# Attention scores in a softmax row: products over 64 partitions, two heads per half, in alternating halves

## What was changed

`q_quads`, with one copy of the queries for each of the four heads of a group, becomes `q_pairs` with two copies: copy 0 keeps heads 0 and 2, copy 1 keeps heads 1 and 3. A score product takes only the 64 partitions of its head's half (heads 0 and 1: partitions 0 to 63; heads 2 and 3: 64 to 127), where one of the two heads is zero in the copy. The heads are now the innermost index of both kinds of product and go 0, 2, 1, 3 for the maxima and 2, 0, 3, 1 for the shifted scores. In a slot TensorE does the stages and the shift rows first; then an even slot issues the maximum product and the shifted-score product, an odd slot the two the other way round. So the halves alternate over the whole sequence of score products. GpSimd's copy is 1024 elements wide instead of 2048, four times a row.

```diff
-    put("quad_mask", p[:, None] // QR == np.arange(HJ)[None, :])
+    put("pair_mask", p[:, None] // QR % 2 == np.arange(2)[None, :])
...
-        q_quads = sb("q_quads", [P, HG, HJ, S], F32R)
+        q_pairs = sb("q_pairs", [P, HG, 2, S], F32R)
...
+        def max_head(a):
+            return a // (HJ * NT), a // HJ % NT, (0, 2, 1, 3)[a % HJ]
+        def exp_head(m):
+            return m // (HJ * NT), m // HJ % NT, (2, 0, 3, 1)[m % HJ]
...
-                        sp.dma_start(q_quads[r:r + 2, g, j, :].bitcast(F32),
+                        sp.dma_start(q_pairs[r:r + 2, g, j % 2, :].bitcast(F32),
...
-                nc.gpsimd.tensor_tensor(q_quads[:, g], kq_parts[:, 2 * g + 1, :].bitcast(F32).unsqueeze(1)
-                                        .broadcast_to([P, HJ, S]),
-                                        const("quad_mask").unsqueeze(2).broadcast_to([P, HJ, S]), ALU.mult)\
-                    .then_inc(quads_ready, 1)
+                nc.gpsimd.tensor_tensor(q_pairs[:, g], kq_parts[:, 2 * g + 1, :].bitcast(F32).unsqueeze(1)
+                                        .broadcast_to([P, 2, S]),
+                                        const("pair_mask").unsqueeze(2).broadcast_to([P, 2, S]), ALU.mult)\
+                    .then_inc(pairs_ready, 1)
...
-            def k_part(g):
-                return kq_parts[:, 2 * g, :]
+            def key_rows(g, j):
+                return kq_parts[2 * QR * (j // 2):2 * QR * (j // 2 + 1), 2 * g, :]
+            def query_rows(g, j):
+                return q_pairs[2 * QR * (j // 2):2 * QR * (j // 2 + 1), g, j % 2, :]
...
-                g, j, t = a // (HJ * NT), a // NT % HJ, a % NT
+                g, t, j = max_head(a)
...
-                mm(bank[:, a % 2, :], tile(q_quads[:, g, j], t), k_part(g), start=True, stop=True)\
+                mm(bank[:, a % 2, :], tile(query_rows(g, j), t), key_rows(g, j), start=True, stop=True)\
                     .then_inc(max_mm, 1)
...
-                g, t, j = m // (NT * HJ), m // HJ % NT, m % HJ
+                g, t, j = exp_head(m)
...
-                mm(bank[:, 2 + m % 2, :], tile(k_part(g), t), q_quads[:, g, j],
+                mm(bank[:, 2 + m % 2, :], tile(key_rows(g, j), t), query_rows(g, j),
                    start=True, stop=True).then_inc(s2_mm, 1)
...
                     row, a = max_tile(i, following, s)
-                    if row is not None:
-                        max_scores(row, a, has_ahead)
                     for stage in stages:
                         stage.go_on(s)
+                    if i is not None and s % 16 == SHIFT % 16 and SHIFT <= s < SHIFT + 16 * HG:
+                        shift_rows(i, (s - SHIFT) // 16, has_next)
+                    if row is not None and s % 2 == 0:
+                        max_scores(row, a, has_ahead)
+                    if i is not None and 0 <= s - LAG_S2 < NQ:
+                        shifted_scores(i, s - LAG_S2)
+                    if row is not None and s % 2 == 1:
+                        max_scores(row, a, has_ahead)
                     if i is None:
                         continue
-                    if s % 16 == SHIFT % 16 and SHIFT <= s < SHIFT + 16 * HG:
-                        shift_rows(i, (s - SHIFT) // 16, has_next)
-                    if 0 <= s - LAG_S2 < NQ:
-                        shifted_scores(i, s - LAG_S2)
```

More of the change, by code:

```diff
@@ L100 @@
 for _name, _n in (("ident", P), ("causal", P), ("blockdiag", P), ("half_mask", HEADS // 2), ("cos", 4 * HD),
-                  ("sin", 4 * HD), ("k_sel", 3), ("q_sel", 3), ("quad_mask", HJ), ("rank", E), ("ones", P),
+                  ("sin", 4 * HD), ("k_sel", 3), ("q_sel", 3), ("pair_mask", 2), ("rank", E), ("ones", P),
                   ("tile_starts", TILES), ("slot_tiles", SLOT_TILES), ("upto", E * E), ("tokens", TILES),
@@ L332, in build @@
         parts_ready = sem("parts_ready")
-        quads_ready = sem("quads_ready")
+        pairs_ready = sem("pairs_ready")
         max_mm = sem("max_mm")
@@ L561, in modulate, with query_pairs @@
                     .then_inc(h_ready, 1)
-            def query_quads(row, g):
+            def query_pairs(row, g):
                 pool.wait_ge(parts_ready, row * 2 * HG + 2 * g + 2)
-                nc.gpsimd.tensor_tensor(q_quads[:, g], kq_parts[:, 2 * g + 1, :].bitcast(F32).unsqueeze(1)
-                                        .broadcast_to([P, HJ, S]),
-                                        const("quad_mask").unsqueeze(2).broadcast_to([P, HJ, S]), ALU.mult)\
-                    .then_inc(quads_ready, 1)
+                nc.gpsimd.tensor_tensor(q_pairs[:, g], kq_parts[:, 2 * g + 1, :].bitcast(F32).unsqueeze(1)
+                                        .broadcast_to([P, 2, S]),
+                                        const("pair_mask").unsqueeze(2).broadcast_to([P, 2, S]), ALU.mult)\
+                    .then_inc(pairs_ready, 1)
             def cross(row):
@@ L618, in softmax_row @@
                 if after is not None:
-                    query_quads(after, 0)
-                    query_quads(after, 1)
+                    query_pairs(after, 0)
+                    query_pairs(after, 1)
                 if ahead is not None:
@@ L623, in softmax_row @@
                 if after is not None:
-                    query_quads(after, 2)
+                    query_pairs(after, 2)
                 if ahead is not None:
@@ L628, in softmax_row @@
                 if after is not None:
-                    query_quads(after, 3)
+                    query_pairs(after, 3)
             rsqrt(var_ready, rstd_ready, 1)
@@ L755, in softmax_row @@
                     if 0 <= m < NQ:
-                        w, j = divmod(m, HJ)
+                        w, j = m // HJ, exp_head(m)[2]
                         act.wait_ge(s2_mm, i * NQ + m + 1)
-                        if j == 0 and w >= EXP_RING:
+                        if m % HJ == 0 and w >= EXP_RING:
                             act.wait_ge(pv_mm, i * HG * NT + w + 1 - EXP_RING)
@@ L1004, in finish @@
                 mm(bank[:, 4, 2 * P:2 * P + NT * E], const("ones"), flat, start=True, stop=True).then_inc(counted, 1)
-            def k_part(g):
-                return kq_parts[:, 2 * g, :]
+            def key_rows(g, j):
+                return kq_parts[2 * QR * (j // 2):2 * QR * (j // 2 + 1), 2 * g, :]
+            def query_rows(g, j):
+                return q_pairs[2 * QR * (j // 2):2 * QR * (j // 2 + 1), g, j % 2, :]
             def max_scores(i, a, has_next):
-                g, j, t = a // (HJ * NT), a // NT % HJ, a % NT
-                if j == t == 0:
-                    pe.wait_ge(quads_ready, i * HG + g + 1)
+                g, t, j = max_head(a)
+                if a % (HJ * NT) == 0:
+                    pe.wait_ge(pairs_ready, i * HG + g + 1)
                 if a >= 2:
```

## The computation

```python
h = _layernorm(x, axis=-1) * (1 + cb) + sb
x = x + gb * _L0_ffn_ref(h, ...)

def _msa(x, w_qkv, w_proj):                       # b = 8, n = 512, H = 16, DK = 8
    b, n, d = x.shape
    qkv = (x @ w_qkv).reshape(b, n, 3, H, DK)
    q = qkv[:, :, 0].transpose(0, 2, 1, 3)
    k = qkv[:, :, 1].transpose(0, 2, 1, 3)
    v = qkv[:, :, 2].transpose(0, 2, 1, 3)
    attn = jnp.einsum('bhnd,bhmd->bhnm', q, k) * (1.0 / np.sqrt(DK))
    attn = jax.nn.softmax(attn, axis=-1)
    y = jnp.einsum('bhnm,bhmd->bhnd', attn, v)
    y = y.transpose(0, 2, 1, 3).reshape(b, n, d)
    return y @ w_proj
```

## The kernel as it stood

| | |
|---|---|
| median of 3 runs | 1079.31 us (1079.25 to 1082.32) |
| profiled execution, its time / its span | 1082.48 us / 1080.4 us |
| granted TensorE clock, mean | 0.939 of full speed |
| busy, TensorE matmul / weight load | 894.5 us (83%) / 474.3 us (44%) |
| busy, VectorE / ScalarE / GpSimd | 707.9 us (66%) / 485.8 us (45%) / 372.2 us (34%) |
| the chain that ended last | PE 42%, DVE 22%, issue 21%, POOL 9%, ACT 4% |
| largest lines of the chain | negmax L1426 9%; L837 6%; L1020 6%; L1060 6%; L949 5%; L1045 5% |
| maximum products L1020 | 512, mean 479 ns |
| shifted-score products L1045 | 512, mean 483 ns |
| maxima L1426 on VectorE | 512, mean 683 ns |
| exponentials L760 on ScalarE | 512, mean 597 ns |

### One profiled run, no edit

One profiled execution on the slowest core, in us unless ns is written; L12 is line 12 of the kernel. 1 busy time (PEld: TensorE's weight loads), 2 busy tenths in 40 slices (PEclk: granted clock), 3 DMA queues, 4 the chain that ended last, 5 costly groups with the idle time before them and its releaser, 6 DMA issues.

```text
span 1080.4 us, 16980 instructions
## 1 busy us (share of the span) xinstructions
PE 894.5 (83%) x5122; PEld 474.3 (44%) x5123; DVE 707.9 (66%) x1803; ACT 485.8 (45%) x914; POOL 372.2 (34%) x285
## 2 busy tenths in 40 slices
PE   4544799898899889888988898889888879854996
PEld 1222354345434544354435343544354335333996
DVE  3346689478847894688568856886689477423453
ACT  2003135813572357235823573267326725622663
POOL 2316402631363135413541345134513412012565
PEclk9677799999999999999999999999999998976999
DMA  2000000000200010002000200010001000054442
GB/s 77 1 10 7 1 2 18 2 1 3 57 1 1 1 57 1 0 1 57 1 0 1 57 1 0 1 57 1 0 2 41 1 1 33 10 163 148 120 130 63
DMA packets 25544, 30.45 MB, mean 28 GB/s; under 512 B 4595, under 2 KB 20872, under 8 KB 25504
## 3 DMA queue, kind: packets, MB, share of 16 engines
q1 hardware_dynamic: 21600, 20.74, 7.4%
q0 software_dynamic: 3328, 8.41, 2.2%
q10 hardware_dynamic: 576, 0.79, 0.2%
HBM read 19.19 MB, written 10.73 MB: 28 GB/s over the span
## 4 chain that ended last, share of the span: by engine, by line
PE 42%; DVE 22%; issue 21%; POOL 9%; ACT 4%; POOLq 0%; DVEq 0%; DMA 0%; ACTq 0%; SPq 0%
DVE negmax L1426 9%; PE bank L837 6%; PE bank L1020 6%; PE bank L1060 6%; PE bank L949 5%; PE bank L1045 5%; PE bank L860 4%; POOL out L654 3%; PE bank L823 3%; DVE stats L1193 2%; DVE norm L1214 2%; DVE scores_m L1235 2%; ACT exps L760 1%; PE bank L888 1%; DVE rot L1282 1%
## 5 line engine op out<-in xcount | busy, mean ns | idle before, releaser
L760 ACT ACTIVATE exps<-bank 128x512 f32<-128x512 f32 x512 | 294.3, 597 | 256.7 <-PE bank L1045 251.3
L1426 DVE TENSOR_REDUCE negmax<-bank 128x1 f32<-128x512 f32 x512 | 339.9, 683 | 43.1 <-PE bank L1020 41.9
L1020 PE MATMUL bank<-kq_parts,q_quads 128*128 128x512 f32 x512 | 241.3, 479 | 51.8 <-DVE negmax L1426 46.4
L1045 PE MATMUL bank<-q_quads,kq_parts 128*128 128x512 f32 x512 | 241.5, 483 | 13.0 <-ACT exps L760 12.8
L1020 PEld LDWEIGHTS bank<-kq_parts,q_quads 128*128 128x128 f32 x512 | 97.0, 191 | 222.7 <-DVE negmax L1426 183.5
L536 POOL TENSOR_TENSOR rstd<-vareps,minus_half 128x4 f32<-128x4 f32 x40 | 40.7, 1018 | 439.3 <-DVE vareps L1207 439.3
L566 POOL TENSOR_TENSOR q_quads<-kq_parts,table 128x2048 fp32r<-128x2048 f32 x32 | 120.7, 3774 | 131.0 <-DVE kq_parts L1326 131.0
L1060 PE MATMUL bank<-exps,vones 128*32 128x512 f32 x1024 | 136.0, 604 | 10.7 <-ACT yT L765 10.7
L1045 PEld LDWEIGHTS bank<-q_quads,kq_parts 128*128 128x128 f32 x512 | 96.0, 190 | 89.9 <-ACT exps L760 63.0
L1235 DVE TENSOR_TENSOR scores_m<-bank,table 128x1024 f32<-128x1024 f32 x64 | 78.1, 1221 | 33.2 <-PE bank L837 32.9
L837 PE MATMUL bank<-q_blocks,kT 64*128 64x512 f32 x256 | 76.9, 678 | 10.3 <-DVE scores_m L1235 6.4
(11 more groups left out here) (165 smaller groups left out, 1093.2 us busy)
## 6 DMA issues: line engine op xcount, KB each, us to landing
q_blocks<-slots SPq DMA_DIRECT2D x40, 192.5 KB, 2.5
x<-in_x SPq DMA_DIRECT2D x8, 256.0 KB, 8.2
rows<-modulation SPq DMA_DIRECT2D x8, 256.0 KB, 8.1
q_quads<-shiftT SPq DMA_DIRECT2D x128, 4.0 KB
exps<-in_w SPq DMA_DIRECT2D x1, 2048.0 KB, 9.3
mod_bc<-modulation SPq DMA_DIRECT2D x8, 192.0 KB, 3.1
slots<-q_blocks SPq DMA_DIRECT2D x5, 192.5 KB, 4.5
slots<-q_blocks ACTq DMA_DIRECT2D x4, 192.5 KB, 4.5
```

The lines of the kernel that those rows point to most:

```text
L760: nc.scalar.activation(exps[:, w % EXP_RING, j, :], bank[:, 2 + m % 2, :], ACT.Exp, scale=SCALE)\
L1020: mm(bank[:, a % 2, :], tile(q_quads[:, g, j], t), k_part(g), start=True, stop=True)\
L1045: mm(bank[:, 2 + m % 2, :], tile(k_part(g), t), q_quads[:, g, j], start=True, stop=True).then_inc(s2_mm, 1)
L1426: V.tensor_reduce(negmax[:, g, j, t:t + 1], bank[:, a % 2, :], AX, ALU.max, negate=True)\
```

## Measured

New time over old: 1.173, so slower.

The changed kernel takes 1273.51 us (median of 4 runs, 1257.46 to 1277.12); the kernel before took 1080.82 us beside it. The ratio is 1.173 (95% interval 1.162 to 1.184): about 193 us, or 17%, slower. The forecast was 1064 us with a range up to 1086 us. It missed on the wrong side.

What follows compares the result with a forecast made beforehand. It took VectorE and its hand-over with TensorE to bound a row's first regime, TensorE's order the second. Pair gains of 2 to 3 and 0.5 us less 1 to 1.5 gave about 1.9 us a row, times eight 15: 1064 us, range 1044 to 1086.

Steps and rivals of the forecast that it cites:

- the sum: Whole kernel: about 1.9 us a row saved, times eight, 15 us, giving 1064 us.
- The price of a pair: TensorE's score products: two 64-partition products side by side should take some 0.28 us instead of 0.46.
- the term, up to 7 us a row on TensorE: About 40 slots a row with paired products; 2 to 3 us counted, plus 0.5 us from second-regime shifted-score neighbours.
- The order of issue: Stages ahead of the maximum product: VectorE's next bank comes later, about 0.3 us in four or five places, 1 to 1.5 us a row.
- the worst case: Softmax rows: VectorE gains nothing, ten 0.3 us waits, 1 us given back; 2 us a row slower, 1095 us; slower by over 0.3%: 0.24.
- "VectorE has only about 1 us in 10 to give": Slots with both products: VectorE's small slack limits up to 7 us a row to a counted 2 to 3 us.
- GpSimd's copy: The 3.77 us copy should halve, some 60 us in all, but hardly on the chain inside a row: nothing counted.

## Looking back

### Why the prediction was wrong

The main cause: with score products over 64 partitions, which use half of the array, TensorE's granted clock falls, from 0.94 to 0.80 in the mean. With the products alone changed, in the old order of issue, the kernel took 1207.0 us (before: 1082.17 us) at a clock of 0.83. Some 90 to 110 of the whole 193 us go with the clock, by estimate, 10 to 30 with changes of shape between products, and 70 to 80 with the order of issue (full products in the new order: 1155.45 us, before 1078.05 us).

**The clock was not in the sum at all.** The kernel before ran at half clock, 1.2 GHz, for 134 of its 1080 us, 38 of them from its first score product to its last; I took that as given. The changed one did so for 506 of 1272 us, 404 of them between its score products. What came before a fall shows in windows of the changed kernel (window, length, busy of TensorE, weight loads, VectorE, ScalarE and GpSimd, clock, DMA):

```profile
630.00:635.00 5.00, 4.14 (x23) 1.62 (x26) 2.63 (x3) 3.74 (x7) 2.24 (x1) 1.00 0.00 0
635.00:640.00 5.00, 3.25 (x20) 1.24 (x21) 0.00 (x0) 4.09 (x8) 4.26 (x3) 0.90 0.00 0
640.00:645.00 5.00, 5.00 (x18) 1.56 (x10) 0.81 (x3) 0.04 (x1) 3.77 (x3) 0.50 0.00 0
```

and of the same stretch of program with products over 128 partitions in the same order:

```profile
573.00:578.00 5.00, 4.30 (x25) 1.99 (x22) 2.02 (x3) 3.65 (x7) 3.63 (x1) 1.00 0.00 0
578.00:583.00 5.00, 3.51 (x18) 1.28 (x18) 0.36 (x2) 3.04 (x6) 5.00 (x4) 1.00 0.00 0
583.00:588.00 5.00, 4.87 (x22) 1.50 (x18) 2.50 (x4) 2.35 (x4) 3.30 (x2) 1.00 0.00 0
```

TensorE is about as busy by the records (3.25 and 3.51 of 5 us in the second window; the difference is one pair that ran side by side), and one kernel keeps its clock while the other loses it. What the fall costs stands in the chain of waits of the changed kernel, at half clock, against 1.06 us for the same four products (L845) at full clock:

```profile
685.73 1.86 PE bank L868 x32
687.59 0.73 PE bank L873 x2
688.32 2.01 PE bank L845 x4
```

The Trainium skill, "TensorE: Matmul & The Clock Gate", Part 1, says that an activity monitor sets this clock by how busy TensorE has been. The traces have two levels of it, 0.5 and 1.0. The page's sentence alone doesn't tell the kernels here apart: TensorE was busy for 78% of the span in the changed kernel and in the one with its order and full products. What the runs here show: the same number of products in the same order had a mean clock of 0.93 over 128 partitions and 0.80 over 64; adding 346 useless full products to the changed kernel raised it from 0.80 to 0.85; and 474 more changes of shape with full score products left it at 0.92 (0.93 with the same small products and no such change).

**The price of a pair was mis-sized.** I took two 64-partition products side by side for 0.28 us, from four such products in the kernel before that took 1.06 us where two full ones took 0.86. They do run side by side. But the 0.2 us was not the price of standing beside each other: it was that of going from a product over 128 partitions to one over 64, and it falls due again for the next product of 128 partitions. A pair took 0.43 us, and the product behind it 1.06 instead of 0.86: 1.49 us for what took 1.32 (0.46 and 0.86). A single 64-partition score product between two full ones costs 0.4 us more than before (0.43 and 1.05 us where 0.24 and 0.86 stood). The trace of before held the evidence, a score product of 0.23 us that took 0.43 us behind any product of another shape. With 474 such changes added to full products the kernel rose by 52 us, 0.11 us each, and the change brings 272 of them beyond its order. So the term, up to 7 us a row on TensorE of which I counted 2 to 3 and 0.5, was a loss of up to 4 us a row.

**The order of issue was seen and mis-sized.** I gave it 1 to 1.5 us a row, and 3 us in the worst case. With the new order and full products the kernel took 1155.45 us against 1078.05 us: nearly 10 us a row. I had counted only the places where TensorE waits for VectorE. The real price is on the other side. When the stages stand ahead of the maximum product, VectorE no longer has that product to reduce while up to 2.8 us of stages run; it waited 143.9 us for those products instead of 41.9, and won back 24 us of waits for the stages' results. The kernel with the stages first but without the swap in odd slots, where the change issues the shifted-score product before the maximum product, took 1154.14 us, so the swap is not the cause.

**"VectorE has only about 1 us in 10 to give"** was meant as a bound on the gain. No run tested it as one, for there was no gain; I should have read it as a warning: an engine that is 90% busy has little slack for a later hand-over.

**GpSimd's copy** was put at nothing. It fell from 3.77 to 2.06 us, 55 us in all, in a kernel that got slower; nothing measured speaks against the nothing, though the smaller copy wasn't tried alone.

What stays open: the share of the clock comes from laying traces side by side and from the scatter between runs of one kernel (about 0.3 us for each us more at half clock), not from a kernel in which the clock alone was changed; a useless full product on the changed kernel, meant for that, cost 55 us there and 53 us on full products and doesn't part the clock from its own price and from the changes of shape that it adds. Nor does a run tell what it is about the 64-partition products that goes with the lower clock: the empty half, or the shorter time that two of them take side by side.

### What to carry to other kernels

Before making products narrower to run them side by side, count how often the shape of the products changes, and read the price of one change from the spacing of products that already have a neighbour of another shape. Products over half of the partitions can cost more in granted clock than they give back in time, and the loss falls on every other product too: put the clock row of the page into the sum. In a kernel where two engines hand banks to each other in program order, what is issued between two hand-overs is a term of its own; move the consumer's product behind a long stage only if the consumer has more than that stage's length of work in hand.

### What the runs showed of the hardware

- Two products over different halves of the partitions start together in the records (609.41 and 609.41 us), with fp32r operands and two banks.
- A change between products of the shapes 128*128, 64*128 and 128*32 costs about 0.2 us in the spacing (0.43 us where 0.23 stood, 1.06 us where 0.86 stood). 474 more of them, to and from 64*128, cost 0.11 us each in the time of the whole kernel (52 us).
- With the same order and about the same busy time of TensorE, the kernel with products over 64 partitions had a mean granted clock of 0.80, and that with products over 128 had 0.93.
- Among runs of one kernel, 1 us more at half clock goes with about 0.3 us more time (1255.4 us at 0.818 and 1275.0 us at 0.797; 1146.8 us at 0.934 and 1162.7 us at 0.913).
